# First head of a graph attention stage: order of the small work, of the weight loads, and the place of the split tile

## What was changed

It moves the split tile from the second to the third of each head. The low half of it is made while VectorE is at tile 5, between that tile's two passes; the two halves of Wh are made one tile later on both engines, and the second part of a head's result is read one tile earlier. In the first head, ScalarE makes the rectified row of tile 4 ahead of the first exponential, takes the last x2T tile out before the first e_dst row, and VectorE adds the last residual row (`keep_x2`) and fills bank 7 later. SyncE loads w4, M32, w_row, wv and v_row inside the first three heads instead of before and at the beginning of the first.

```diff
--- before.py
+++ after.py
@@ -31,7 +31,7 @@
 X_SCALE = 2.0 ** 11
 Y_SCALE = 2.0 ** 6
 TA = 6
-SPLIT = (1,)
+SPLIT = (2,)
 SOFT = (4, 7, 9)
 AHEAD = 4
 WH_GAIN = 2.0 ** -9
@@ -433,10 +433,6 @@
                     sp.wait_ge(mask_ready, t - 1)
                 sp.dma_start(r_st[:, b, 0:N], adj[bass.ts(t, P), 0:N]).then_inc(ld_m[b], 16)
             tiles(sp, load_mask)
-            sp.wait_ge(x2T_ps, T)
-            sp.wait_ge(x2_kept, T)
-            sp.dma_start(w4, w4T.rearrange("(k p) d -> p k d", p=P)).then_inc(ld_mlp, 16)
-
             sp.wait_ge(ed_ready, T)
             sp.dma_start(scratch[:, 0, :], edrow[0:H, :]).then_inc(ed_stored, 16)
             sp.dma_start(scratch[:, 1, :], edrow[ED - H:ED, :]).then_inc(ed_stored, 16)
@@ -450,12 +446,19 @@
 
             sp.wait_ge(fold_stored[0], 16 * 3)
             sp.wait_ge(fold_stored[1], 16 * 2)
-            sp.wait_ge(wh_ps, T)
+            sp.wait_ge(d_used, 1)
+            load_d(2, 0)
+            sp.wait_ge(g_ready, T + TA)
             sp.dma_start(M32, folded[0:D, :].rearrange("(k p) d -> p k d", p=P)).then_inc(ld_fold, 16)
             sp.dma_start(w_row, folded[D:D + 1, :][0].partition_broadcast(P)).then_inc(ld_fold, 16)
+            sp.wait_ge(d_used, 2)
+            load_d(3, 1)
+            sp.wait_ge(g_ready, 2 * T + TA)
             sp.dma_start(wv, wvT.rearrange("(k p) d -> p k d", p=P)).then_inc(ld_qkv, 16)
             sp.dma_start(v_row, bv[0].partition_broadcast(P)).then_inc(ld_bv, 16)
-            with sp.Fori(1, H // 2) as hp:
+            sp.wait_ge(x2_kept, T)
+            sp.dma_start(w4, w4T.rearrange("(k p) d -> p k d", p=P)).then_inc(ld_mlp, 16)
+            with sp.Fori(2, H // 2) as hp:
                 sp.wait_ge(d_used, 2 * hp - 1)
                 load_d(2 * hp, 0)
                 sp.wait_ge(d_used, 2 * hp)
@@ -658,11 +661,10 @@
 
             tiles(act, project_out, 2)
             act.wait_ge(ay_done, T)
+            x2T_out(T - 1, 0)
             row_out(0)
-            x2T_out(T - 1, 0)
             row_out(1)
             row_out(2)
-            wh_out(T - 2, 1)
 
 
             def turned(s):
@@ -697,6 +699,10 @@
                 nc.scalar.activation(E[:, (hh + k) % 2, :], drow[:, hh, 0, :], ACT.Relu, scale=1.0 - LEAK,
                                      bias=es_pair[:, s:s + 1]).then_inc(relu_part, 1)
 
+            act.wait_ge(dve_g, 1)
+            leaky(0, SOFT[0])
+            wh_out(T - 2, 1)
+
             def exps(hp, ends=False):
                 first = isinstance(hp, int) and hp == 0
                 for s in range(2 * T):
@@ -707,20 +713,20 @@
                     if not (first and s < 2):
                         act.wait_ge(pt_ps, n - 1)
                     if first and s == 1:
-                        act.wait_ge(pad_ready, 8)
+                        act.wait_ge(pad_ready, 7)
                     nc.scalar.activation(PR[s % 2][:, 0:N], src, ACT.Exp, scale=-1.0, bias=top).then_inc(p_ready, 1)
                     if first and s == 0:
                         wh_out(T - 1, 0)
                         act.wait_ge(wh_ready, T)
                     if not (first and s == 0):
                         take_pt(n - 1, (s - 1) % (2 * T))
-                    if t == 0:
+                    if t == 1:
                         h = 2 * hp + hh
                         if not (first and hh == 0):
                             act.wait_ge(o_done, (h - 1) * T + SPLIT[-1] + 1)
                         nc.scalar.activation(wh_parts[:, :, 1, 0:HD], Wh[:, :, bass.ts(h, 1), 0:HD].rearrange(
                             "p t h d -> p t (h d)"), ACT.Copy, scale=wh_sc[:, 0:1]).then_inc(wp_hi, 1)
-                    if t + AHEAD in SOFT:
+                    if t + AHEAD in SOFT and not (first and s == 0):
                         leaky(hp, s + AHEAD)
             exps(0)
             with act.Fori(1, H // 2) as hp:
@@ -1094,7 +1100,8 @@
                 layer_norm(ch, t, b, x2[:, b, :]).then_inc(x2_ready, 1)
                 assert ch.n == K1 - 1, ch.n
                 dve.wait_ge(x2_ready, t + 1)
-                v.tensor_tensor(r_x[:, t, :], x2[:, b, :], brow[:], ALU.add).then_inc(x2_kept, 1)
+                if before_end(t, 1):
+                    keep_x2(t, b)
                 v.memset(junk[:], 0.0).then_inc(dve_ln1, 1)
                 if at_least(t, 1):
                     x2T_low(t - 1, 1 - b)
@@ -1102,6 +1109,9 @@
                     logits(t - 2, b)
                 if at_least(t, 3):
                     take_ed(t - 3, 1 - b)
+
+            def keep_x2(t, b):
+                v.tensor_tensor(r_x[:, t, :], x2[:, b, :], brow[:], ALU.add).then_inc(x2_kept, 1)
 
             def x2T_low(t, b):
                 dve.wait_ge(x2T_hi, t + 1)
@@ -1191,8 +1201,12 @@
                     if first and s == 1:
                         dve.wait_ge(ed_stored, 16 * 2)
                         v.memset(PR1[:, N:NP], 0.0).then_inc(pad_ready, 1)
+                    if first and s == 3:
                         dve.wait_ge(ed_ps, T)
                         v.memset(ps[64:P, 7, :], 1.0).then_inc(pad_ready, 1)
+                    if first and s == T - 1:
+                        dve.wait_ge(x2_ready, T)
+                        keep_x2(T - 1, 0)
                     if t in SOFT:
                         k = SOFT.index(t)
                         dve.wait_ge(g_ready, n)
@@ -1204,25 +1218,27 @@
                             dve.wait_ge(p_ready, hp * 2 * T + u + 1)
                         ch(v.scalar_tensor_tensor(out=dst, in0=drow[:, hh, 0, :], scalar=es_pair[:, s:s + 1],
                                                   in1=drow[:, hh, 1, :], op0=ALU.add, op1=ALU.max))
+                    if t - 3 in SPLIT and t not in SOFT:
+                        turn_lo(hp, s - 3)
                     v.memset(junk[:], 0.0)
                     v.tensor_tensor_reduce(out=dst, in0=dst, in1=mask[:, t, :], scale=-1.0,
                                            scalar=BIG, op0=ALU.add, op1=ALU.min,
                                            accum_out=top).then_inc(g_ready, 1)
+                    if t - 3 in SPLIT and t in SOFT:
+                        turn_lo(hp, s - 3)
                     if t == T - 1:
                         dve.wait_ge(g_ready, n + 1)
                         v.memset(junk[:], 0.0).then_inc(d_used, 1)
-                    if t == 2:
+                    if t == 3:
                         dve.wait_ge(wp_hi, h + 1)
                         v.scalar_tensor_tensor(out=wh_parts[:, :, 0, 0:HD], in0=Wh[:, :, bass.ts(h, 1), 0:HD].rearrange(
                             "p t h d -> p t (h d)"), scalar=wh_sc[:, 0:1], in1=wh_parts[:, :, 1, 0:HD], op0=ALU.mult,
                             op1=ALU.subtract).then_inc(wp_ready, 1)
-                    if t - 2 in SPLIT:
-                        turn_lo(hp, s - 2)
                     if t == 9:
                         dve.wait_ge(o_done, h * T + TA)
                         take_enc(ch, h, 6, 0, TA).then_inc(enc_a, 1)
                         dve.wait_ge(enc_a, h + 1)
-                    if t == 5 and not (first and hh == 0):
+                    if t == 4 and not (first and hh == 0):
                         dve.wait_ge(o_done, h * T)
                         take_enc(ch, h - 1, 7, TA, T - TA).then_inc(enc_b, 1)
                         dve.wait_ge(enc_b, h)
```

## What the kernel has to compute

```python
Wh = jnp.einsum('nf,hfd->hnd', x, W)              # 8 heads of 64
e_src = jnp.einsum('hnd,hd->hn', Wh, a1)
e_dst = jnp.einsum('hnd,hd->hn', Wh, a2)
e = jax.nn.leaky_relu(e_src[:, :, None] + e_dst[:, None, :], ALPHA)
e = jnp.where(adj[None] > 0, e, NEG)
att = jax.nn.softmax(e, axis=-1)
h = jnp.einsum('hnm,hmd->hnd', att, Wh)
h = jax.nn.elu(h)
enc = jnp.transpose(h, (1, 0, 2)).reshape(x.shape[0], -1)
out = jax.nn.relu(enc @ W1.T + b1)                # three more such layers, W2 to W4
```

## Where the time went without the edit

| what | value |
|---|---|
| median of 3 runs | 961.1 us (960.14 to 962.8) |
| profiled execution | 961.43 us, span 959.6 us, mean granted clock 0.979 |
| PE busy | 914.2 us, 95% of the span |
| PE weight loads (overlap PE) | 617.9 us, 64% |
| DVE busy | 702.4 us, 73% |
| ACT busy | 445.5 us, 46% |
| chain that ended last | PE 76%, DVE 10%, issue 5%, ACT 4%, DMA 3% |
| fp32 products of the heads (L1612), DVE mask pass (L1208) | 200.5 us x1760, 137.8 us x88 |
| exponentials (L711), copies out of PSUM (L681) | 62.5 + 62.6 us x88, 107.2 us x80 |
| summed soft rows (GpSimd's queue) | x24, 677.0 KB, 5.3 us to landing |

### Profiler output for the unedited kernel

How to read it: one execution, slowest core, us unless ns; L and a number is a source line. 1 busy time by engine, 2 the same in 40 slices (tenths; PEclk the granted TensorE clock), 3 DMA queues, 4 the chain that set the end, 5 groups by cost and what they waited for, 6 DMA issues and landing times.

```text
span 959.6 us, 16169 instructions
## 1 busy us (share of the span) xinstructions
PE 914.2 (95%) x6129; PEld 617.9 (64%) x6129; DVE 702.4 (73%) x1399; ACT 445.5 (46%) x445; POOL 40.2 (4%) x52
## 2 busy tenths in 40 slices
PE   5999999999999889999999999998998999999994
PEld 2444454444455589999999999994545665565541
DVE  5798975217556678999899988967696576776774
ACT  3672450110111278988988988975422212112110
POOL 0010000000000000000100100000000000000000
PEclk9999989999999879999999999999999999999996
DMA  9879020014220263434434333211000011121110
GB/s 356 346 165 344 32 86 2 0 34 156 67 78 29 70 183 96 81 103 103 88 87 102 82 100 63 58 29 58 0 1 1 31 41 42 40 80 40 43 50 17
DMA packets 23228, 81.14 MB, mean 85 GB/s; under 512 B 2611, under 2 KB 4019, under 8 KB 23182
## 3 DMA queue, kind: packets, MB, share of 16 engines
q1 hardware_dynamic: 19150, 61.00, 18.0%
q0 software_dynamic: 4032, 19.52, 10.4%
HBM read 57.08 MB, written 3.91 MB: 64 GB/s over the span
## 4 chain that ended last, share of the span: by engine, by line
PE 76%; DVE 10%; issue 5%; ACT 4%; DMA 3%; SPq 1%; ACTq 0%; POOL 0%; DVEq 0%
PE ps L1512 21%; PE ps L1460 17%; PE ps L1612 15%; PE ps L1629 9%; PE ps L1450 3%; DMA r_s<-in_adjT_dram 3%; PE ps L1659 2%; PE ps L1441 2%; PE ps L1432 1%; PE ps L1760 1%; DVE r_st L1173 1%; ACT r_st L679 1%; DVE bns L956 1%; PE ps L1682 1%; PE ps L1477 1%
## 5 line engine op out<-in xcount | busy, mean ns | idle before, releaser
L1612 PE MATMUL ps<-r_s,r_st 128*128 (+2 forms) x1760 | 200.5, 270 | 0.0
L1612 PEld LDWEIGHTS ps<-r_s,r_st 128*128 128x128 f32 (+1 forms) x1760 | 197.4, 189 | 0.9
L1208 DVE CUSTOM_DVE_ANT_0 r_at<-r_at,r_s 128x1354 f32<-128x1354 f32 x88 | 137.8, 1566 | 6.0 <-issue 3.1
L681 ACT ACTIVATE r_st<-ps 128x1408 f32<-128x1408 f32 x80 | 107.2, 1340 | 40.3 <-PE ps L1629 40.1
L1205 DVE SCALAR_TENSOR_TENSOR r_at<-r_at,es_pair 128x1354 f32<-128x1354 f32 x64 | 104.1, 1626 | 7.5 <-ACT r_at L711 3.4
L1512 PE MATMUL ps<-r_y,r_s 128*128 (+3 forms) x924 | 107.1, 277 | 0.8 <-DVE r_s L1326 0.8
L1512 PEld LDWEIGHTS ps<-r_y,r_s 128*128 128x128 f16 x924 | 69.0, 98 | 38.1 <-DVE r_s L1326 1.0
L1512 PE MATMUL ps<-r_at 128*128 128x512 f16 x363 | 82.7, 387 | 3.1 <-DVE r_at L1356 3.1
L1460 PE MATMUL ps<-r_xs,r_s 128*128 128x512 f16 x363 | 80.2, 385 | 0.0
L1460 PE MATMUL ps<-r_y,r_at 128*128 128x512 f16 x363 | 80.0, 379 | 0.0
L821 ACT ACTIVATE r_s<-r_s,nmax,k 128x1354 f32<-128x1354 f32 x11 | 16.7, 1516 | 119.3 <-DVE nmax L1351 119.3
(11 more groups left out here) (268 smaller groups left out, 1197.3 us busy)
## 6 DMA issues: line engine op xcount, KB each, us to landing
r_at<-r_at POOLq DMA_DIRECT2D x24, 677.0 KB, 5.3
r_st<-in_adj_dram SPq DMA_DIRECT2D x22, 677.0 KB, 4.0
r_at<-e_dst_rows SPq DMA_DIRECT2D x7, 1354.0 KB, 6.1
r_s<-in_adjT_dram SPq DMA_DIRECT2D x3, 2112.0 KB, 21.8
r_st<-in_adj_dram SPq DMA_DIRECT2D x6, 704.0 KB, 9.4
r_xs<-in_adj_dram SPq DMA_DIRECT2D x5, 704.0 KB, 10.7
r_y<-in_xT_dram SPq DMA_DIRECT2D x4, 704.0 KB, 11.7
out_dram<-r_x SPq DMA_DIRECT2D x10, 256.0 KB
```

The source lines that it names most:

```text
L681: nc.scalar.activation(PT[:, s % 2, :], src, ACT.Copy).then_inc(pt_ready, 1)
L1208: v.tensor_tensor_reduce(out=dst, in0=dst, in1=mask[:, t, :], scale=-1.0, scalar=BIG, op0=ALU.add, op1=ALU.min, accum_out=top).then_inc(g_ ...
L1612: last = mm(ps[0:w, bank, c0:c0 + HW], PT[:, s % 2, j * P:j * P + w], Wh[:, j, bass.ts(h, 1), :].rearrange("p h d -> p (h d)"), start=(j = ...
```

## On the chip

Change in run time: +0.27%.

| | median us | range | executions |
|---|---|---|---|
| kernel before | 960.71 | 958.7 to 985.15 | 22 |
| changed kernel | 963.84 | 959.56 to 965.77 | 22 |

The ratio is 1.0027, 95% interval 1.0017 to 1.0038; the one disturbed execution of 985.15 us has no part in it. The profiled execution of the changed kernel took 961.61 us, with a span of 959.8 us at a mean granted clock of 0.990.

What follows compares the result with a forecast made beforehand. TensorE was taken to set the pace in the heads, 37.68 us busy in 38.00. From 961.1 us, 5 came off for the first head's start and 1.2 for the later heads' waits: 954.9 us, range 951.5 to 959.5.

Steps and rivals of the forecast that it cites:

- The start: Start of the first head: work leaves the chain ahead of the second exponential, second transposes come sooner; net about 5 us.
- 9 us at half clock: TensorE at the start of the first head: this stretch shrinks by some 4.5 us if the clock stays up.
- VectorE's wait of 4.64 us for that row: Summed row, first head: wait goes as weights no longer share the DMA engines; pays nothing, as TensorE didn't wait for it.
- the wait of 0.32 us can go: Seven later heads: TensorE's wait for VectorE's low half before the split product goes; at most 2.2 us, half taken.
- meet transfers that have several microseconds to spare: Weight loads moved inside the heads: the transfers they meet have slack, so no cost was put in the sum.
- The way in which I said it could end slower: Every head: low half about 1.2 us late, giving 965.7 us; chance of slower 0.06.
- the extra pass of 1.6 us: VectorE in every head: the added pass ahead of the low half, which could make it about 1.2 us late.

Runs made afterwards that it cites:

- the start alone: Changed kernel with split tile back at the second of each head and loads put back, w4 alone staying in the third head: 956.48 us, ratio 0.9959.

## Looking back

### Why the prediction was wrong

I forecast 954.9 us, with a range of 951.5 to 959.5 us; the changed kernel takes 963.84 us for 960.71 before.

**The start came, smaller than forecast, and in part by another way.** I forecast that the last residual row, the fill of bank 7, the rectified row and the first scaling of Wh would leave the chain, that the clock would then stay up, so that 9 us at half clock shrink by 4.5, and that TensorE would wait some 2 us for the first low half: 5 us net. In the traces the second transposes came 4.3 us sooner, the clock was 1.00 where it had been 0.50, the wait was 2.26 us, and the fifth tile's transposes began 6.3 us sooner. Timed alone, the start brought 3.9 us (956.48 us, ratio 0.9959).

Two steps of this sum don't hold. The half clock was priced as if nothing else held the fifth tile, but in the kernel before its exponential ended at 354.33 us, since the summed row landed only at 351.10 us, and the transposes began at 354.76: full clock alone would have given some 0.5 us there (an estimate from these rows). And VectorE's wait of 4.64 us for that row, which I said "pays nothing", was thus the next limit; it went because the row is issued 9.5 us earlier, and not because the loads left (it was gone with them put back too). In a trace of the changed order with the loads back, the clock was 0.66 over 336 to 341 us and the first split product began at 347.44 us, for 347.48 at full clock: such a fall of the clock cost nothing there, since VectorE's low half came last.

Why 3.9 us were timed and 6.3 us read is open in part. The profiled execution of the kernel before (961.43 us) lies 1.2 us above its median of 960.26, and that of the start alone (954.65 us) 1.8 us below its own. Of 26 other executions of the kernel before, 5 had the profiled one's mean clock of 0.979 (mean time 961.9 us) and 16 had 0.985 to 0.987 (959.4 us), but four with 0.981 to 0.983 took 963.2 us, so the time does not simply follow the mean clock, and no trace shows where the other executions ran slower. The Trainium skill, on the page "TensorE: Matmul & The Clock Gate", section "Part 1: The HAM clock gate (the "warmup" mystery)", says of the matmuls at the lower clock when a kernel starts that their number is "run-variable". The traces show the like in mid-kernel: with the same start of the heads, the clock over 330 to 341 us was 1.00 in one trace and 0.84 in another.

**The step that failed first: "the wait of 0.32 us can go".** The sum had a gain of 1.2 us for it; the later split tile with all that moved with it cost some 3.6 us (0.0037). I took the low half one tile later to be in time, or at worst slowed by the soft row. The main cause of the measured outcome is an operation of the change that I left out of the sum: the reading of the previous head's second part moved from tile 5 to tile 4, and so ahead of the low half in VectorE's order. It and the gaps around it hold VectorE for 1.09 us; the low half began at 542.41 us though its input was there at about 540.9 us, and TensorE waited 0.80 to 1.05 us per head in place of 0.32. With this one reading put back behind the low half, and all else as in the changed kernel, the time was 955.95 us (0.9951, where the whole change has 1.0027): 7.3 us. TensorE then waited not at all in the last four heads. The forecast of a wait that vanishes was thus right for the place of the split tile, and undersized: the place is worth 0.6 us a head, of which 0.4 to 0.5 us are the wait and the rest pauses at each head's first tile that I had not seen. What was wrong was one line of the order.

**The second step that failed: the weight loads "meet transfers that have several microseconds to spare".** In the third head 1.75 MB of wv, v_row and w4 (1024, 256 and 512 KB) were issued from 426.06 us on, and the summed soft row issued at 430.33 us was used 9.1 us later in place of 5.3. VectorE stood for 5.50 us, TensorE then waited 0.76 and 2.32 us, and its clock fell for part of 462 to 472 us (0.83). With the loads put back to the first head the ratio fell from 1.0027 to 0.9996; with wv and v_row alone put back, to 0.9985 and the wait to 1.66 us. In all three pairs of kernels that differ in these loads alone they cost 3 to 4 us (0.0031, 0.0038 and 0.0041 of the time). I had the transfer's slack against its own use by VectorE wrong: in the kernel before, VectorE waited for such rows in several heads already (1.06 us at 478.75 us), so there was none. The cost is no smaller with the low half in time (0.0041, the pair with the late reading), though TensorE's wait behind it was (1.00 us in place of 2.32). The Trainium skill, on the page "DMA: Bandwidth & Descriptors", section "Queues, rings and completion order", says that each DMA engine takes turns between the queues it has work for, packet by packet. The trace agrees as far as it goes: a row in GpSimd's queue was slowed, from 5.3 to 9.1 us, by bytes in SyncE's. That this is by turns no run here shows.

**The way in which I said it could end slower** was the low half about 1.2 us late in every head, at 965.7 us. That is nearly what came (0.80 to 1.05 us of waiting, 963.84 us), but with a chance of 0.06, since I had looked for the lateness in the extra pass of 1.6 us and not in the reading in front of it. The pass alone is harmless from the fifth head on: with the reading behind, the low half ends 0.15 us before TensorE takes it up. That the time lies near 965.7 us is in part luck, since my sum for it had 9.6 us for the low half and nothing for the loads.

**Where the start's gain went,** then: 3.9 us gained, some 3.6 us lost by the move of the split tile with its early reading and some 3.6 us to the loads (0.0037 and 0.0038 of 960 us), which leaves the change some 3 us slower. The 3.6 us are a difference: the early reading costs 7.3 us, and the later place of the split tile gives back 4.4 to 4.7 (0.0046 and 0.0049, the kernels with the late reading beside those with the split tile put back). With both put right the same kernel took 953.13 us (0.9910).

### What to carry to other kernels

When a change moves a critical product to a later place, go through the list of the engine that feeds it, operation by operation, up to that place: here one small reading of 1.1 us, moved along in the same edit, decided between 0.5% faster and 0.3% slower. A load that is in nobody's way by its own deadline still shares the DMA engines with the small transfers that an engine is waiting for; place it where those have measured room, not where the destination happens to be free. And before a stretch at low clock is priced, look for what would hold its end at full clock, here a row that landed at 351.10 us; a single profiled execution is also not the median (961.43 for 960.26 us, 954.65 for 956.48 us).

### What the runs showed of the hardware that I had not expected

- A wait that the timeline writes as 0.32 us took 0.4 to 0.5 us by the starts of the matmuls around it (1.70 us from the transposes to the split product, where 1.21 or 1.32 us are there without a wait). Further pauses of 0.16 to 0.24 us a head had no bracket at all and show only in the starts.
- 1.75 MB in one queue stretched a 677 KB transfer of another queue from 5.3 to 9.1 us from issue to use; with the 0.5 MB of w4 alone beside it, it was 5.3 us.
- A single wait of TensorE doesn't tell whether its clock falls. After waits of 0.76 and 2.32 us it was 0.83 over 462 to 472 us; after a wait of 2.26 us at 347.48 us it stayed at 1.00, and after one of 2.25 us at 349.30 us, in the kernel with wv and v_row put back, it was 0.85 over 350 to 360 us.
- Executions of the kernel before with a mean clock of 0.979 and of 0.985 to 0.987 differ by 2.5 us on average, but those with 0.981 to 0.983 were slower than both (963.2 us).
